# Values' product of an attention layer: one batch's high and low key parts stacked in the partitions

### What is the reference?

```python
q = rms_norm(layernorm(x) @ q_w + q_b, nq_s).reshape(B, S, H, D)       # B=64, S=64, H=16, D=128
k_img = rms_norm(ctx @ ki_w + ki_b, nki_s).reshape(B, -1, H, D)
v_img = (ctx @ vi_w + vi_b).reshape(B, -1, H, D)
attn = softmax(einsum('bshd,blhd->bhsl', q, k_img) / sqrt(D))
out = einsum('bhsl,blhd->bshd', attn, v_img)                             # values' product
x = x + out.reshape(B, S, H * D) @ o_w + o_b
x = x + ffn(layernorm(x))                                                # mx-quantised, bf16
```

### What was edited?

The high and low parts of the values now lie in one tile, `v_both`, which has for each batch one 128-partition weight: the batch's high part in one half of the partitions and its low part in the other. ScalarE writes the high part as before, and copies the second batch's high part into that batch's slot with one further instruction per head. VectorE writes the low part to a stage of two heads' blocks (in the space of the former output buffer), and two DMAs of 128 KB per pair of slots move it across partitions into `v_both`. VectorE waits for the last pair's move before it writes the stage again.

The probabilities are written twice side by side (ScalarE's high part and GpSimd's low part are now 128x1024 instead of 128x512), so that their transposes hold the same 64 keys in both halves of the partitions. The zeros between batches and their memsets are gone. The values' product is 8 batches x 2 parts = 16 matmuls of 64 columns per head instead of 12 of 128, and low times low comes with it. The result of a block is added into the ring of inputs itself, and stored from there.

Two places not shown are the same edit in the last tile (`d_values`, `last_probs_high`, `last_probs_low`), and `first_up_out` waits for the stores instead of for `y_done`.

```diff
-        v_h, v_l = sb("v_h", [P, 2, BLOCKS, 512], F16), sb("v_l", [P, 2, BLOCKS, 512], F16)
+        v_both = sb("v_both", [P, 2, BLOCKS, 2, 512], F16)
+        v_low = k["y_out"][:].rearrange("p a d -> p (a d)").bitcast(F16).rearrange("p (i n) -> p i n", i=2)
...
-        p_T = sb("p_T", [P, 2, 2, BLOCKS, 2, P], F16)
+        p_T = sb("p_T", [P, 2, 2, 2 * BLOCKS, P], F16)
...
-        def by_half(ap):
-            return ap[:].rearrange("p (b c t) -> p b c t", c=4, t=SEQ)[:, :, 0:4:3, :]
-
-        def halves_of(ap):
+        def in_copies(ap):
             return ap[:].rearrange("p (b i t) -> p b i t", i=2, t=SEQ)
+
+        def for_copies(ap):
+            return ap[:].rearrange("p (b t) -> p b t", t=SEQ).unsqueeze(2).to_broadcast([P, 2 * BLOCKS, 2, SEQ])
+
+        def low_stage(turn, u, s):
+
+            if turn.first == 0 and u == 0 and s < 2:
+                return p_T[:, 1, 0, :, :].rearrange("p b t -> p (b t)")[:, s * 512:(s + 1) * 512]
+            return v_low[:, s % 2, :]
+
+        def low_stages(turn, u, pair):
+
+            if turn.first == 0 and u == 0 and pair == 0:
+                return p_T[:, 1, 0, :, :].rearrange("p b t -> p (b t)").rearrange("p (i n) -> p i n", i=2)
+            return v_low[:, :, :]
+
+        def moved_count(n):
+
+            return 32 * (n.value // 2)
...
-                    need(sp, y_done, b + -RING, n_blocks)
+                    if (b + -RING).exists(n_blocks):
+                        sp.wait_ge(stored[u % 2], half_count(b + -RING, u % 2))
...
+                    if pair.first == 1:
+                        sp.wait_ge(v_moved, 32)
+                    for part, (half, ready) in enumerate(((probs_h, probs_hi), (probs_l, probs_lo))):
                         need(sp, ready, pair, n_pairs)
-                        sp.dma_start_transpose(p_T[:, pair.first % 2, part, :, :, :].rearrange("p b i t -> p (b i) t"),
-                                               half[:]).then_inc(done, 16)
+                        sp.dma_start_transpose(p_T[:, pair.first % 2, part, :, :], half[:]).then_inc(p_turned, 16)

+                def move_values(turn, u, pair):
+
+                    n = at_tile(turn, HEADS, QUAD * u + 2 * pair + 1)
+                    sp.wait_ge(v_hi, 2 * (n.value + 1))
+                    sp.wait_ge(v_lo, n.value + 1)
+                    low = low_stages(turn, u, pair)
+                    blocks = slice(2 * pair, 2 * pair + 2)
+                    sp.dma_start(v_both[SEQ:P, u % 2, blocks, 0, :], low[0:SEQ, :, :]).then_inc(v_moved, 16)
+                    sp.dma_start(v_both[0:SEQ, u % 2, blocks, 1, :], low[SEQ:P, :, :]).then_inc(v_moved, 16)
...
+                        move_values(turn, u, 1)
+                        b, block_turn, v = block_of(turn, u, -7)
                         if b.exists(n_blocks) and b.first != late_z.first:
                             need(sp, y_done, b, n_blocks)
-                            sp.dma_start(out_rows[bass.ds(b.value * P, P), :], y_out[:, v % 2, :]).then_inc(stored[v % 2], 16)
+                            sp.dma_start(out_rows[bass.ds(b.value * P, P), :], ring(block_turn, v)).then_inc(stored[v % 2], 16)
...
-                    need(pe, ph_turned, pair, n_pairs, 16)
-                    need(pe, pl_turned, pair, n_pairs, 16)
-                    need(pe, v_lo, quad_end, n_heads)
+                    need(pe, p_turned, pair, n_pairs, 32)
+                    pe.wait_ge(v_moved, moved_count(quad_end + 1))
                     need(pe, o_added, n + -5, n_heads)
                     values(bank_a, u, s)
 
                 def values(bank_a, u, s):
-                    for b in range(BLOCKS):
-                        for i, (v, p) in enumerate(passes(v_h, v_l, 0, 1)):
-                            mm = pe.matmul(bank_a[:, b * P:(b + 1) * P], v[:, u, b, s * HEAD:(s + 1) * HEAD],
-                                           p_T[:, s // 2, p, b, :, (s % 2) * SEQ:(s % 2 + 1) * SEQ], start=i == 0, stop=i == 2)
+                    for b in range(2 * BLOCKS):
+                        for part in range(2):
+                            mm = pe.matmul(bank_a[:, b * SEQ:(b + 1) * SEQ], v_both[:, u, b // 2, b % 2, s * HEAD:(s + 1) * HEAD],
+                                           p_T[:, s // 2, part, b, (s % 2) * SEQ:(s % 2 + 1) * SEQ], start=part == 0, stop=part == 1)
...
-                            need(act, ph_turned, pair + -1, n_pairs, 16)
-                            act.activation(by_half(probs_h), halves_of(probs), ACT.Identity).then_inc(probs_hi, 1)
+                            need(act, p_turned, pair + -1, n_pairs, 32)
+                            act.activation(in_copies(probs_h), for_copies(probs), ACT.Identity).then_inc(probs_hi, 1)
                         if n.exists(n_heads):
                             need(act, v_mm, n, n_heads)
-                            act.activation(v_h[:, u % 2, s, :], product_bank(j, "v")[:], ACT.Identity).then_inc(v_hi, 1)
+                            act.activation(v_both[:, u % 2, s, 0, :], product_bank(j, "v")[:], ACT.Identity).then_inc(v_hi, 1)
...
+                        if n.exists(n_heads):
+                            need(act, v_hi, n, n_heads, 2, 1)
+                            act.activation(v_both[SEQ:P, u % 2, s, 1, :], v_both[SEQ:P, u % 2, s, 0, :], ACT.Identity).then_inc(v_hi, 1)
...
-                        before = b + -2
-                        if before.exists(n_blocks):
-                            pool.wait_ge(stored[u % 2], half_count(before, u % 2))
-                        pool.tensor_tensor(y_out[:, u % 2, :], res[:], ring(block_turn, u), ALU.add).then_inc(y_done, 1)
+                        x_b = ring(block_turn, u)
+                        pool.tensor_tensor(x_b, res[:], x_b, ALU.add).then_inc(y_done, 1)
...
-                            need(pool, pl_turned, pair + -1, n_pairs, 16)
-                            pool.tensor_tensor(by_half(probs_l), halves_of(probs), by_half(probs_h), ALU.subtract).then_inc(probs_lo, 1)
+                            need(pool, p_turned, pair + -1, n_pairs, 32)
+                            pool.tensor_tensor(in_copies(probs_l), for_copies(probs), in_copies(probs_h), ALU.subtract).then_inc(probs_lo, 1)
...
+                def values_low(turn, n, j):
+                    u, s = j // QUAD, j % QUAD
+                    need(dve, v_hi, n, n_heads, 2, 1)
+                    if s % 2 == 0 and n.value >= 4:
+                        dve.wait_ge(v_moved, moved_count(n))
+                    low(low_stage(turn, u, s), product_bank(j, "v")[:], v_both[:, u % 2, s, 0, :], v_lo)
...
-                    zero(t[:].rearrange("p (b c t) -> p b c t", c=4, t=SEQ)[:, :, 1:3, :])
```

More of the change, by code:

```diff
@@ L584, in main @@
         x_ring, late, ff_area = k["x_ring"], k["late"], k["ff_area"]
-        y_out, g_tmp = k["y_out"], k["g_tmp"]
+        g_tmp = k["g_tmp"]
         ln_stats, ln_mv, ln_rstd = sb("ln_stats", [P, 6], F32), sb("ln_mv", [P, 2], F32), sb("ln_rstd", [P, 1], F32)
@@ L635, in main @@
         q_hi, k_hi, v_hi, av_hi, exp_done = (sem(n) for n in ("q_hi", "k_hi", "v_hi", "av_hi", "exp_done"))
-        ph_turned, pl_turned = sem("ph_turned"), sem("pl_turned")
+        p_turned, v_moved = sem("p_turned"), sem("v_moved")
         g_turned, diag_set = sem("g_turned"), sem("diag_set")
@@ L886, in turn_probs @@
                     need(sp, av_mm, pair + -2, n_pairs, 2)
-                    if pair.first == 0:
-                        sp.wait_ge(zeroed, 7)
-                    for part, (half, ready, done) in enumerate(((probs_h, probs_hi, ph_turned), (probs_l, probs_lo, pl_turned))):
+                    if pair.first == 1:
+                        sp.wait_ge(v_moved, 32)
+                    for part, (half, ready) in enumerate(((probs_h, probs_hi), (probs_l, probs_lo))):
                         need(sp, ready, pair, n_pairs)
-                        sp.dma_start_transpose(p_T[:, pair.first % 2, part, :, :, :].rearrange("p b i t -> p (b i) t"),
-                                               half[:]).then_inc(done, 16)
+                        sp.dma_start_transpose(p_T[:, pair.first % 2, part, :, :], half[:]).then_inc(p_turned, 16)
[7 more added lines that the diff above has]
+                    sp.dma_start(v_both[0:SEQ, u % 2, blocks, 1, :], low[SEQ:P, :, :]).then_inc(v_moved, 16)
                 def spread_factors(b, block_turn, u):
@@ L922, in body @@
                         turn_probs(at_tile(turn, 8, 2 * u - 1))
+                        move_values(turn, u, 0)
                         if turn.first == 0 and u == 1:
@@ L940, in body @@
                             turn_probs(at_tile(turn, 8, 2 * u))
-                        b, _, v = block_of(turn, u, -7)
+                        move_values(turn, u, 1)
+                        b, block_turn, v = block_of(turn, u, -7)
                         if b.exists(n_blocks) and b.first != late_z.first:
                             need(sp, y_done, b, n_blocks)
```

(25 more changed lines are left out.)

### Where does the old version spend its time?

The page is one execution under the profiler, slowest core; times in us unless marked ns, Lnnn a source line. Parts: engine busy times, 40 slices in busy tenths (PEclk is TensorE's granted clock), DMA queues, the critical chain, the costliest instruction groups (busy, mean ns, idle before and its releaser), DMA issues.

```text
span 1043.5 us, 25213 instructions
## 1 busy us (share of the span) xinstructions
PE 999.3 (96%) x9679; PEld 670.7 (64%) x9679; DVE 886.6 (85%) x2066; ACT 562.1 (54%) x852; POOL 670.7 (64%) x786
## 2 busy tenths in 40 slices
PE   7888999999999999999999999999999999999875
PEld 6745666666666666666666666666666666656633
DVE  5988887778888988898888988898888988888795
ACT  3644445455555556555565555555565555655344
POOL 3145554557767777777767777777777766665655
PEclk9999999999999999999999999999999999999989
DMA  9334343333334433333434333433423333222201
GB/s 355 135 81 111 53 65 64 64 65 54 70 68 74 74 75 62 77 74 65 76 63 75 73 74 67 71 79 59 79 64 74 59 63 58 43 52 57 46 1 36
DMA packets 221942, 77.19 MB, mean 74 GB/s; under 512 B 202928, under 2 KB 218880, under 8 KB 221312
## 3 DMA queue, kind: packets, MB, share of 16 engines
q1 hardware_dynamic: 221664, 75.54, 35.2%
q10 hardware_dynamic: 160, 0.04, 0.0%
HBM read 22.06 MB, written 4.19 MB: 25 GB/s over the span
## 4 chain that ended last, share of the span: by engine, by line
PE 81%; DVE 7%; POOL 3%; issue 2%; ACT 1%; DMA 0%; POOLq 0%; DVEq 0%; SPq 0%
PE bank L966 29%; PE bank L1017 14%; PE bank L1052 14%; PE bank L1003 8%; PE bank L1035 7%; PE bank L1076 2%; PE bank L1138 2%; PE bank L1148 2%; PE bank L1119 0%; DVE gram_row L2123 0%; POOL scores L1603 0%; DVE a_l L2005 0%; PE bank L1223 0%; DVE q_l L1960 0%; DVE k_l L1988 0%
## 5 line engine op out<-in xcount | busy, mean ns | idle before, releaser
L1367 ACT ACTIVATE q_h<-bank,vecs 128x512 f16<-128x512 f32 x128 | 87.9, 687 | 199.4 <-PE bank L966 199.3
L2005 DVE SCALAR_TENSOR_TENSOR a_l<-bank,vecs,a_h 128x512 f16<-128x512 f32 x124 | 92.8, 749 | 73.5 <-ACT a_h L1401 73.5
L1052 PE MATMUL bank<-wo_h,a_h 128*128 128x256 f16 x480 | 130.8, 273 | 1.3 <-issue 1.1
L1052 PE MATMUL bank<-wo_l,a_h 128*128 128x256 f16 x480 | 130.8, 273 | 0.0
L1052 PE MATMUL bank<-wo_h,a_l 128*128 128x256 f16 x480 | 130.8, 273 | 0.0
L1603 POOL TENSOR_TENSOR scores<-scores,row_max 128x512 f32<-128x512 f32 x63 | 65.7, 1042 | 93.3 <-DVE row_max L1982 93.3
L1614 POOL TENSOR_TENSOR scores<-scores,row_inv 128x512 f32<-128x512 f32 x63 | 65.6, 1042 | 70.7 <-DVE row_inv L2011 70.5
L1389 ACT ACTIVATE k_h<-bank,vecs 128x512 f16<-128x512 f32 x128 | 87.5, 683 | 37.7 <-PE bank L966 37.5
L1988 DVE SCALAR_TENSOR_TENSOR k_l<-bank,vecs,k_h 128x512 f16<-128x512 f32 x128 | 95.4, 745 | 13.4 <-ACT k_h L1389 13.1
L1035 PE MATMUL bank<-p_T,v_h 128*128 128x128 f16 x1024 | 99.3, 219 | 5.3 <-issue 5.3
L1003 PE MATMUL bank<-k_h,q_h 128*128 128x64 f16 x1024 | 103.1, 193 | 0.5 <-issue 0.4
(11 more groups left out here) (380 smaller groups left out, 3178.5 us busy)
## 6 DMA issues: line engine op xcount, KB each, us to landing
x_ring<-in_x_dram SPq DMA_DIRECT2D x32, 128.0 KB, 2.5
inputs<-in_ctx_dram SPq DMA_DIRECT2D x30, 128.0 KB, 2.2
out_dram<-y_out SPq DMA_DIRECT2D x27, 128.0 KB, 1.7
raw_k<-in_L_xattn_ki_w_dram SPq DMA_DIRECT2D x4, 512.0 KB, 5.5
raw_q<-in_L_xattn_q_w_dram SPq DMA_DIRECT2D x4, 512.0 KB, 10.4
raw_v<-in_L_xattn_vi_w_dram SPq DMA_DIRECT2D x1, 2048.0 KB, 17.9
factors<-f_block SPq DMA_DIRECT2D x112, 16.0 KB, 1.8
x_ring<-in_L_xattn_nq_s_dram SPq DMA_DIRECT2D x1, 1024.0 KB, 10.0
```

Of the source, the lines that this page charges most:

```text
L1052: mm = pe.matmul(bank_o[:, 0:DIM], a[:, quad % 2, h, s * P:(s + 1) * P], w[:, head * DIM:(head + 1) * DIM], start=h == 0 and i == 0, stop= ...
L1367: act.activation(q_h[:, j % 2, :, half], product_bank(j, "q")[:].rearrange("p (b t) -> p b t", t=SEQ), ACT.Identity, bias=vecs[:, j:j + 1] ...
L2005: dve.scalar_tensor_tensor(a_l[:, (u - 1) % 2, s, :], product_bank(j, "a")[:], value_bias(j), a_h[:, (u - 1) % 2, s, :], ALU.add, ALU.subt ...
```

### How long did it take before?

| what | value |
|---|---|
| median of 3 runs | 1045.81 us (1044.24 to 1047.77) |
| the profiled execution's own time | 1045.36 us |
| its span in the trace | 1043.5 us |
| TensorE (PE) busy | 999.3 us, 96% |
| VectorE (DVE) busy | 886.6 us, 85% |
| GpSimd (POOL) busy | 670.7 us, 64% |
| ScalarE (ACT) busy | 562.1 us, 54% |
| DMA queue 1, share of 16 engines | 35.2%, 75.54 MB |
| TensorE in the chain that ended last | 81% |
| transposes of the probabilities, issue to landing | 3.2 us (median of 64, high and low alike) |

### Faster or slower?

New time over old: 1.0226, so slower.

| | median us | runs |
|---|---|---|
| before | 1045.57 | 1044.24 to 1047.77, 4 runs |
| after the change | 1071.1 | 1067.82 to 1071.97, 4 runs |

The ratio is 1.0226, with a 95% interval of 1.0205 to 1.0247: the change costs 2.3%, about 24 us by the ratio and 25.5 by the medians, where a gain was forecast. The profiled execution of the changed kernel took 1071.05 us; its span is 1069.1 us.

What follows compares the result with a forecast made beforehand. The prediction took TensorE, busy 600.00 of 600 us in the steady part, as the limit. From 1045.8 us it took off 26 saved and added 5 given back, forecasting 1025 us, range 1017 to 1044.

Steps and rivals of the forecast that it cites:

- TensorE's saving comes off the end: Steady part: TensorE, busy 600.00 of 600 us, is the limit, so its 0.20 us per head shortens the kernel, 26 us.
- what is added on ScalarE and GpSimd has room: Softmax engines: about half a microsecond per slot more on ScalarE, about one per pair on GpSimd; both have room.
- the moves are the risk: Quad's last slot: 128 KB moves, estimated 2.2 us, end near 539.5 to 540.5, just where TensorE needs them.
- its strongest rival: Moves queue behind transposes, land 2 us later; TensorE stands 1.5 us in 32 quads: 1068 us; slower overall 0.13.
- the tail costs 1 to 2 us: Tail: the doubled probabilities add 1 to 2 us, counted within the about 5 us given back.
- 26 saved: Values' product: 16 narrow matmuls take 0.47 us against 0.67, 0.20 us per head over 128 heads, 26 us.
- 5 given back: Stalls of a few tenths of a microsecond in some of 32 quads plus 1 to 2 us in the tail.

### Why was the prediction wrong?

**The main cause of the outcome is the probabilities written twice.** With them written once on both engines, and all the rest of the change kept (the second copy stays zero, so its terms are left out), the kernel took 1041.7 us (ratio 0.9953) instead of 1071.1 (1.0226): 29 us, more than the whole loss of 24. GpSimd's doubled write alone accounts for 16 us of it (1053.6 us with that one put back), ScalarE's alone for 7 (1063.1 us).

**That TensorE's saving comes off the end.** This was the first step, from TensorE busy 600.00 of 600 us and VectorE only 527.59, and it failed. The narrow matmuls take 0.47 us per head instead of 0.67, just as forecast, 26 us in all. But the kernel before with the narrow matmuls as its only change gained 14.7 us (1032.3 us, ratio 0.9859). A busy share of 88% did not mean 12% of room: VectorE's other 12% is for the most part a wait inside its own loop, from the softmax's row maximum through GpSimd's subtraction and ScalarE's exp to the high part of the values' product, 2.5 us per four slots, and faster matmuls hardly shorten it (2.3 with the narrow ones). A slot is one head's turn on TensorE. With the narrow matmuls alone VectorE's loop of work and waits sets the pace at 28.81 us per four slots, against 29.27 before, so the room was 0.46 us and not 12%. No row of the busy table shows that; the timeline of the kernel before does:

```profile
526.13 0.69 DVE L1982 TENSOR_REDUCE row_max<-scores 128x8 f32<-128x512 f32 x1
526.90 1.04 POOL L1603 TENSOR_TENSOR scores<-scores,row_max 128x512 f32<-128x512 f32 x1 [2.49 <-DVE row_max L1982]
528.21 0.63 ACT L1398 ACTIVATE scores<-scores 128x512 f32<-128x512 f32 x1
528.75 0.67 ACT L1401 ACTIVATE a_h<-bank,vecs 128x512 f16<-128x512 f32 x1
529.45 0.75 DVE L2005 SCALAR_TENSOR_TENSOR a_l<-bank,vecs,a_h 128x512 f16<-128x512 f32 x1 [1.38 <-ACT a_h L1401]
...
532.21 0.74 DVE L1960 SCALAR_TENSOR_TENSOR q_l<-bank,vecs,q_h 128x512 f16<-128x512 f32 x1
533.10 0.27 PE L1052 MATMUL bank<-wo_h,a_h 128*128 128x256 f16 x1
```

VectorE's own row maximum goes round through GpSimd and ScalarE before its low part `a_l` can start, 1.38 us idle here. And q's low part, which ends at 532.95, is waited for by the output projection, which starts 0.15 us later.

**That what is added on ScalarE and GpSimd has room.** The writes were sized right: 0.43 us more on ScalarE (1.06 for 0.63) and 0.98 on GpSimd (2.14 for 1.16), each per pair of heads. ScalarE's total, put at half a microsecond per slot, came to 0.84, as the new copy takes 0.63 and half of 0.43 is added; without that copy the kernel took 1071.7 us, so this miss cost nothing. Both engines still have idle time after the change, and that was beside the point. Both write on the way into VectorE's loop, which had none to give. ScalarE's write stands in front of the values' high part, and VectorE waits 0.37 us per four slots for that part, where it waited 0.01 before. GpSimd's write pushes its next instruction, 1.92 us on `g_tmp`, over VectorE's square of the keys, which went from 0.42 to 0.88 us in the rows read; a further VectorE sum beside other GpSimd work went from 0.29 to 0.42 us. In all 39 cases in the changed kernel and in the one with only ScalarE's write put back where such a square was held up by that instruction, it ended 0.27 to 0.29 us after GpSimd did. The Trainium skill, page "SBUF — State Buffer", section "SBUF: two separate sides", says that a VectorE instruction with two inputs in SBUF and a GpSimd instruction that reads SBUF take a shared port pair as an exclusive lock, so that the one that starts later is blocked until the other is through. By that rule the square, which reads two tiles in SBUF as GpSimd's instruction does, is held to GpSimd's end, and the trace agrees: it ends 0.28 us behind that end.

**That the moves are the risk.** The prediction put the danger in the latency of the 128 KB moves, expected them just in time, and gave as its strongest rival 1068 us from moves landing 2 us later. The time came close to that, but not by that way: the moves land in 2.4 us, as estimated, and without them the kernel still took 1062.5 us. They cost 7 us, most of it in the first two tiles, and in the middle four slots take 29.79 us without them and 29.83 with them. Even those 7 us are not theirs alone: with the moves kept and ScalarE's doubled write put back, the third tile starts as early (274.3 us) as with the moves out (274.2), against 279.7. That the total came near 1068 is luck.

**That the tail costs 1 to 2 us.** From the start of the last slot to the end the trace has 83.4 us after and 77.6 before, 5.8 more. With the probabilities written once it is still 81.9, so the doubling costs 1.5 us there, as forecast; the other 4 us were put at nothing. With the moves out the tail is 80.3. TensorE's granted clock, which changes between 2.4 and 1.2 GHz in the tail, averaged 0.86 of full speed there after and 0.93 before, so part of the loss may be the clock; with the moves out it was 0.94 and the tail was still 2.7 us longer than before. Which part of the change costs this was not separated, and it stays open. The same holds for some 4 us in the first two tiles: with the probabilities written once the third tile starts at 273.4 us, with the narrow matmuls alone at 269.1.

**The sum.** Forecast: 26 saved, 5 given back. Measured: 15 of the 26 are to be had, 29 go to the doubled probabilities, and the other parts of the change (moves, copy, the result in the ring) leave 10 between the changed kernel with single writes (0.9953) and the narrow matmuls alone (0.9859). In the traces of those two, 4 of the 10 lie in the first two tiles and 5 in the tail.

### What carries over to other kernels?

When one engine is busy all the time, look for the second loop before counting on a saving: take the engine with the next smallest idle time, see what ends its waits, and if they are waits on its own results coming back through other engines, count them as its work. Work put on engines with idle time is free only if it is not on the way of such a loop; here 1.4 us more per pair of heads, on ScalarE and GpSimd together, cost 29 us, twice the 15 that the narrow matmuls gave by themselves. Check too what an engine that now runs later will lie beside, above all GpSimd beside a VectorE instruction with two inputs in SBUF.

### What did the runs show of the hardware?

VectorE's square of 256 float32 columns with two inputs in SBUF took 0.42 us by itself and up to 1.37 us beside GpSimd's 1.92 us instruction, and each of the 39 that this one held up ended 0.27 to 0.29 us after it, however early it had started. A bfloat16 sum of 256 columns, also with two inputs in SBUF, took 0.29 us by itself and in 20 blocks of the changed kernel 0.42, each time ending 0.15 us after GpSimd's instruction beside it. In the profile both show as a longer duration and not as a wait ahead of the instruction.

Matmuls of 64 columns with 128x128 weights ran at 29 ns apiece, with a new weight load for each (16 from 530.13 to 530.60), and those of 128 columns at 56 ns (12 from 525.87 to 526.54 in the kernel before). Half the columns took half the time, so the loads did not set the pace.

A ScalarE copy of 64 partitions x 512 from SBUF to SBUF took 0.63 us, no less than one of 128 partitions from PSUM (0.58 us for the values' high part).
